# Graph layer: full float32 products, edge statistics kept on chip, first loads on another queue, sliced weight splits

**Profiler page.** One profiled execution on the slowest core, in us unless ns is written; L12 is line 12 of the kernel. 1 busy time (PEld: TensorE's weight loads), 2 busy tenths in 40 slices (PEclk: granted clock), 3 DMA queues, 4 the chain that ended last, 5 costly groups with the idle time before them and its releaser, 6 DMA issues.

```text
span 2525.3 us, 24642 instructions
## 1 busy us (share of the span) xinstructions
PE 2274.4 (90%) x9830; PEld 1779.0 (70%) x9830; DVE 824.6 (33%) x1575; ACT 492.2 (19%) x829; POOL 439.2 (17%) x105
## 2 busy tenths in 40 slices
PE   1899775998994899989999998999999999999998
PEld 0577564776773777767877776866777777777777
DVE  6998535443343611122221215712111111111111
ACT  2896442310111221122221222200000000000000
POOL 4000102222220220210212200231222232222220
PEclk9999897999997899999999998998999999999999
DMA  3001322113112221212322223100001100000002
GB/s 92 27 33 69 97 91 102 61 53 99 42 58 92 87 80 50 76 48 96 112 74 82 69 67 127 43 34 0 34 33 45 55 33 33 33 33 33 33 33 81
DMA packets 52931, 154.27 MB, mean 61 GB/s; under 512 B 3340, under 2 KB 3797, under 8 KB 52713
## 3 DMA queue, kind: packets, MB, share of 16 engines
q1 hardware_dynamic: 36998, 90.09, 10.9%
q0 software_dynamic: 15840, 62.92, 7.2%
HBM read 124.27 MB, written 28.73 MB: 61 GB/s over the span
## 4 chain that ended last, share of the span: by engine, by line
PE 68%; DMA 18%; DVE 8%; ACT 2%; issue 2%; SPq 1%; DVEq 0%; ACTq 0%
PE ps L1053 58%; DMA x_d<-xo 7%; DMA a<-counts_d 5%; PE ps L1134 3%; PE ps L1136 2%; ACT a_hi L570 2%; PE ps L1064 2%; DMA xin<-x_d 2%; DVE hot_k L723 1%; PE ps L1249 1%; DVE counts L732 1%; DVE xo L934 1%; DMA bias<-lstm_b 1%; DVE xin L830 1%; PE ps L1166 1%
## 5 line engine op out<-in xcount | busy, mean ns | idle before, releaser
L1053 PE MATMUL ps<-w_hi,xt_hi 128*125 128x512 f32 x2560 | 1033.6, 404 | 49.5 <-DVE xt_lo L876 26.8
L1053 PE MATMUL ps<-w_lo,xt_hi 128*125 128x512 f32 x2560 | 1017.4, 397 | 0.0
L1053 PE MATMUL ps<-w_hi,xt_lo 128*125 128x512 f32 x2560 | 1015.7, 397 | 0.0
L1053 PEld LDWEIGHTS ps<-w_hi,xt_hi 128*125 128x125 f32 x2560 | 480.3, 188 | 174.5 <-issue 46.1
L1053 PEld LDWEIGHTS ps<-w_hi,xt_lo 128*125 128x125 f32 x2560 | 479.2, 187 | 121.7
L1053 PEld LDWEIGHTS ps<-w_lo,xt_hi 128*125 128x125 f32 x2560 | 479.8, 187 | 112.3
L996 DVE SCALAR_TENSOR_TENSOR acc<-ps,lg,acc 125x512 f32<-125x512 f32 x160 | 120.1, 751 | 743.4 <-PE ps L1053 742.8
L461 POOL TENSOR_TENSOR w_lo<-w_raw,w_hi 128x4096 fp32r<-128x4096 f32 x31 | 280.5, 9049 | 11.1 <-issue 8.5
L1134 PE MATMUL ps<-z_hi,a_hi 125*125 125x512 f32 x400 | 166.2, 415 | 37.1 <-ACT a_hi L570 35.4
L459 POOL CAST w_hi<-w_raw 128x4096 fp32r<-128x4096 f32 x31 | 111.9, 3609 | 313.7 <-DMA w_raw<-expert_w 137.5
L570 ACT ACTIVATE a_hi<-a 125x1250 fp32r<-125x1250 uint16 x40 | 102.6, 2565 | 326.7 <-DMA a<-counts_d 326.7
(11 more groups left out here) (138 smaller groups left out, 1425.8 us busy)
## 6 DMA issues: line engine op xcount, KB each, us to landing
w_raw<-expert_w POOLq DMA_DIRECT2D x16, 2048.0 KB, 8.6
x_d<-xo SPq DMA_DIRECT2D x60, 250.0 KB
w_raw<-lstm_w POOLq DMA_DIRECT2D x6, 2048.0 KB, 11.2
a<-counts_d SPq DMA_DIRECT2D x40, 305.2 KB
xo<-x_d SPq DMA_DIRECT2D x40, 250.0 KB
xin<-x_d SPq DMA_DIRECT2D x18, 500.0 KB
w_raw<-sage_wn POOLq DMA_DIRECT2D x4, 2048.0 KB, 10.6
w_raw<-sage_ws POOLq DMA_DIRECT2D x4, 2048.0 KB, 11.6
```

Source lines behind the costliest of these rows:

```text
L1053: last = mm(dst[0:P, :], xt[:, t, k, :], w[i][:, k, :], start=k == 0 and n == 0, stop=k == KC - 1 and n == 2)
```

**Old kernel.**

| what | us |
|---|---|
| time, median of 3 runs (lowest to highest) | 2540.47 (2538.39 to 2544.73) |
| span of the profiled execution, from its first to its last instruction | 2525.3 |
| PE busy / weight loads busy in that span | 2274.4 / 1779.0 |
| DVE / ACT / POOL busy | 824.6 / 492.2 / 439.2 |

**Computes.**

```python
def _L0_gnn_ref(x, edge_index, W, b):
    n = x.shape[0]
    loops = jnp.arange(n, dtype=edge_index.dtype)
    src = jnp.concatenate([edge_index[0], loops])
    dst = jnp.concatenate([edge_index[1], loops])
    deg = jax.ops.segment_sum(jnp.ones_like(dst, dtype=x.dtype), dst, num_segments=n)
    dinv = jnp.where(deg > 0, jax.lax.rsqrt(deg), jnp.zeros_like(deg))
    norm = dinv[src] * dinv[dst]
    h = x @ W
    msg = h[src] * norm[:, None]
    return jax.nn.relu(jax.ops.segment_sum(msg, dst, num_segments=n) + b)

x = x + _L0_gnn_ref(_layernorm(x, axis=-1), edge_index, L0_gnn_W, L0_gnn_b)
x = x + _L0_ffn_ref(_layernorm(x)[None], ...)[0]      # a gated layer
x = x + _L1_gnn_ref(_layernorm(x), src, dst, ...)     # two SAGE layers
x = x + _L1_ffn_ref(_layernorm(x)[None], ...)[0]      # eight experts
```

**Modification.**

- The first layer's product is one float32 matmul per chunk (`xt_f` by `w_raw`), 160 in all, in the place of three matmuls on high and low parts. The low part of the transposed rows on VectorE and the split of these two weight halves on GpSimd are gone.
- The minima and spans of the groups are spread over the partitions by a matmul of ones with diagonal matrices, into PSUM, and no longer go through DRAM. The block number of an edge's source is one scaled conversion to an integer in the place of nine compare-and-add steps.
- The first tile of rows and the two halves of the first weights are issued by ScalarE at its start, not by SyncE behind the statistics.
- Every later weight split goes in eight slices of a chunk, the cast of one slice ahead of the subtraction of the one before; it was one cast and one subtraction of the whole half.

```diff
+        xt_f = at("xt_f", [128, TILES, KC, P], F32, XT0)
...
-            sp.wait_ge(stat_ready, 1)
-            with nc.allow_non_contiguous_dma(reason="160 numbers"):
-                for i, t in enumerate((gmin, gspan)):
-                    sp.dma_start(stat_d[i].rearrange("(a g) -> g a", a=2), t[:]).then_inc(stat_out, 16)
-            sp.wait_ge(stat_out, 32)
-            sp.dma_start(base_b[:], stat_d[0].partition_broadcast(P)).then_inc(stat_in, 16)
-            sp.dma_start(base_r[:], stat_d[0:1, :]).then_inc(stat_in, 16)
-            sp.dma_start(span_r[:], stat_d[1:2, :]).then_inc(stat_in, 16)
-            for t in range(TILES):
-                if t:
-
-                    sp.wait_ge(y_ready, t)
+            for t in range(1, TILES):
+                sp.wait_ge(y_ready, t)
                 sp.dma_start(xin[0][:], x_t[t]).then_inc(x_landed, 16)
-                if t == 0:
-
-                    for h in range(HALVES):
-                        sp.dma_start(w_raw[h][:], gcn_w[:, h * HALF:(h + 1) * HALF].rearrange("(k p) n -> p k n", p=128))\
-                            .then_inc(gcn_w_landed[h], 16)
...
             def split(n, i):
 
-                nc.gpsimd.tensor_copy(w_hi[i][:], w_raw[i][:]).then_inc(w_hi_made, 1)
-                pool.wait_ge(w_hi_made, n + 1)
-                nc.gpsimd.tensor_tensor(out=w_lo[i][:], in0=w_raw[i][:], in1=w_hi[i][:].bitcast(F32),
-                                        op=ALU.subtract).then_inc(w_ready, 1)
+                for k in range(KC + 1):
+                    if k < KC:
+                        nc.gpsimd.tensor_copy(w_hi[i][:, k], w_raw[i][:, k]).then_inc(w_hi_made, 1)
+                    if k:
+
+                        pool.wait_ge(w_hi_made, (n - N_LSTM) * KC + k)
+                        last = nc.gpsimd.tensor_tensor(out=w_lo[i][:, k - 1], in0=w_raw[i][:, k - 1],
+                                                       in1=w_hi[i][:, k - 1].bitcast(F32), op=ALU.subtract)
+                last.then_inc(w_ready, 1)
...
-            pool.wait_ge(gcn_w_landed[0], 16)
-            split(0, 0)
...
+            for h in range(HALVES):
+                pool.wait_ge(gcn_w_landed[h], 16)
+                pool.sem_inc(w_ready, 1)
...
+            act.dma_start(xin[0][:], x_t[0]).then_inc(x_landed, 16)
+            for h in range(HALVES):
+                act.dma_start(w_raw[h][:], gcn_w[:, h * HALF:(h + 1) * HALF].rearrange("(k p) n -> p k n", p=128))\
+                    .then_inc(gcn_w_landed[h], 16)
             act.wait_ge(const_done, 2)
...
-                    act.activation(xt_hi[:, t, 4 * g:4 * g + 4, :].rearrange("p k n -> p (k n)"),
-                                   t_ps[g][:, 0:4 * P], ACT.Copy).then_inc(t_hi, 1)
+                    act.activation(xt_f[:, t, 4 * g:4 * g + 4, :].rearrange("p k n -> p (k n)"),
+                                   t_ps[g][:, 0:4 * P], ACT.Copy).then_inc(t_free, 1)
...
+            for i, stat in enumerate((gmin, gspan)):
+                for a in range(2):
+                    last = V.tensor_scalar(stat_g[:, i, 80 * a:80 * a + 80], ident[0:80, 0:80], stat[:, a:a + 1], None, ALU.mult)
+            last.then_inc(stat_ready, 1)
+
+            step(V.tensor_scalar(blk_i[:], src_i[:], 1.0 / P, -(P // 2) / P, ALU.mult, ALU.add))
...
-                if q in (PER_TILE - 3, PER_TILE - 2):
-                    g = q - (PER_TILE - 3)
-                    dve.wait_ge(t_hi, 2 * t + g + 1)
-                    V.tensor_tensor(out=xt_lo[:, t, 4 * g:4 * g + 4, :].rearrange("p k n -> p (k n)"), in0=t_ps[g][:, 0:4 * P],
-                                    in1=xt_hi[:, t, 4 * g:4 * g + 4, :].rearrange("p k n -> p (k n)").bitcast(F32),
-                                    op=ALU.subtract).then_inc(t_free, 1)
...
+            pe.wait_ge(stat_ready, 1)
+            mm(stat_ps[0:P, 0:2 * GROUPS], ones_g[:], stat_g[:].rearrange("p i g -> p (i g)"), start=True, stop=True).then_inc(stat_done, 1)
...
-                        last = products(p_bank(t - 2, h), t - 2, h, k)
+                        last = mm(p_bank(t - 2, h)[0:P, :], xt_f[:, t - 2, k, :], w_raw[h][:, k, :], start=k == 0, stop=k == KC - 1)
```

More of the change, by code:

```diff
@@ L77, in build @@
         alo_d = dram("alo_d", [TILES, 2, P, TILES * P // 2])
-        stat_d = dram("stat_d", [2, GROUPS])
         def rows(ap):
@@ L124, in build @@
         src_p = at("src_p", [P, CHUNKS], F32, o)
-        src_b = at("src_b", [P, CHUNKS], F32, o + 1280)
+        stat_g = at("stat_g", [80, 2, GROUPS], F32, o + 1280)
         key = at("key", [P, CHUNKS], F32, o + 2560)
@@ L133, in build @@
         gdst = at("gdst", [80, 2, 2 * P], I32, o + 7424)
-        base_b = at("base_b", [P, GROUPS], F32, o + 10880)
-        base_r = at("base_r", [1, GROUPS], F32, o + 11520)
-        span_r = at("span_r", [1, GROUPS], F32, o + 12160)
+        blk_i = at("blk_i", [P, CHUNKS], I32, o + 10880)
+        base_r = at("base_r", [1, GROUPS], F32, o + 12160)
         addr = at("addr", [1, GROUPS], I32, o + 12800)
@@ L173, in build @@
         ones = at("ones", [P, 1], F32, C0 + 544)
+        ones_g = at("ones_g", [80, P], F32, S0 + 12576)
         dinv = at("dinv", [P, TILES], F32, C0 + 576)
@@ L186, in build @@
         ps = [ctx.enter_context(nc.psum_tensor(f"ps{i}", [128, 512], F32)) for i in range(8)]
-        t_ps, p_ps, hist_ps, deg_ps = ps[0:2], ps[2:5], ps[5:8], ps[7]
+        t_ps, p_ps, hist_ps, deg_ps, stat_ps = ps[0:2], ps[2:5], ps[5:8], ps[7], ps[4]
         def p_bank(t, h):
@@ L199, in build @@
         t_free = sem("t_free")
-        t_hi = sem("t_hi")
         p_full = sem("p_full")
@@ L204, in build @@
         edges_in = sem("edges_in")
-        stat_out = sem("stat_out")
         stat_ready = sem("stat_ready")
-        stat_in = sem("stat_in")
+        stat_done = sem("stat_done")
         iota_done = sem("iota_done")
@@ L237, in build @@
         w_hi_made = sem("w_hi_made")
-        part_hi_made = sem("part_hi_made")
-        part_ready = sem("part_ready")
         w_ready = sem("w_ready")
@@ L682, in _ @@
             step(V.tensor_tensor(gspan[:], gspan[:], gmin[:], ALU.subtract))
-            dve.sem_inc(stat_ready, 1)
             dve.wait_ge(iota_done, 3)
+            V.memset(ones_g[:], 1.0)
+            V.memset(ones[:], 1.0).then_inc(const_done, 1)
             V.tensor_scalar(ident[:], iota[:, 0:P], row_no[:], None, ALU.is_equal).then_inc(const_done, 1)
[L686 to L694, removed]
+            dve.wait_ge(const_done, 2)
+            for i, stat in enumerate((gmin, gspan)):
[3 more added lines that the diff above has]
+            step(V.tensor_scalar(blk_i[:], src_i[:], 1.0 / P, -(P // 2) / P, ALU.mult, ALU.add))
+            V.scalar_tensor_tensor(src_p[:], blk_i[:], float(-P), src_i[:], ALU.mult, ALU.add)
+            step(V.scalar_tensor_tensor(key[:], dst_i[:], float(TILES), blk_i[:], ALU.mult, ALU.add))
+            dve.wait_ge(stat_done, 1)
             step(V.scalar_tensor_tensor(
-                key[:].rearrange("p (g c) -> p g c", c=2), base_b[:].unsqueeze(2).to_broadcast([P, GROUPS, 2]),
+                key[:].rearrange("p (g c) -> p g c", c=2), stat_ps[0:P, 0:GROUPS].unsqueeze(2).to_broadcast([P, GROUPS, 2]),
                 float(-TILES), key[:].rearrange("p (g c) -> p g c", c=2), ALU.mult, ALU.add))
-            step(V.reduce_max(rnd[:, 0:1], span_r[:], AX.X))
+            V.tensor_copy(base_r[:], stat_ps[0:1, 0:GROUPS])
+            step(V.reduce_max(rnd[:, 0:1], stat_ps[0:1, GROUPS:2 * GROUPS], AX.X))
             step(V.tensor_scalar(over_r[:], steps_r[:], rnd[:, 0:1], 1.0, ALU.is_le, ALU.add, accum_out=rnd[:, 1:2]))
@@ L1077, in degrees @@
                 last.then_inc(deg_done, 1)
-            pe.wait_ge(const_done, 2)
+            pe.wait_ge(stat_ready, 1)
+            mm(stat_ps[0:P, 0:2 * GROUPS], ones_g[:], stat_g[:].rearrange("p i g -> p (i g)"), start=True, stop=True).then_inc(stat_done, 1)
             pe.wait_ge(rounds_ready, 1)
@@ L1095, in _ @@
                             pe.wait_ge(t_free, 2 * (t - 1))
-                        if t == 2 and h == 1 and k == 0:
-                            pe.wait_ge(part_ready, 1)
-                        if t == 2 and k == h * (KC // 2):
+                        if t == 2 and k == 0:
                             pe.wait_ge(w_ready, h + 1)
```

**Effect.** Change in run time: -2.9%.

The changed kernel takes 2461.9 us (median of 4 runs, 2457.6 to 2472.7), the kernel before 2539.4 us (4 runs, 2536.7 to 2544.7). The ratio is 0.9705, with a 95% interval from 0.9669 to 0.9741: faster by 2.6 to 3.3%, 77.6 us in the medians.

A forecast was written before the change was run, and what follows sets the result against it. It took the first stage as bound by VectorE held up to about 62 us, then VectorE and TensorE close together; 2540.5 - 38 (start) + 11 + 4 (products) + 0 (slices) = 2517 us, range 2496 to 2685.

The forecast's parts named there:

- Sliced splits of later weights lie off the path: 0.: Later weight splits on GpSimd, after the first layer: cutting them into slices was priced at 0 us.
- The start gets shorter: 38 us.: Start of the first layer: 11 us, 26 us and 1 us go, 38 us gained, all on the path.
- The 26 us that were to go with the first splits: First layer, from the step awaiting statistics to the second tile's statistics: 45 us shrink to about 19, so 26 go.
- the 11 us ahead of that step: First layer's start: without the trip to DRAM the step at 24.3 us comes at about 13 us, 11 us earlier.
- Eight tile steps of 18.3 us, 11 us more, and 4 us at the end.: First layer's float32 products: TensorE bounds tile steps of 18.3 us, 11 us more, plus about 4 us after the last group.
- The clock stays at half under float32 matmuls: First layer's products: at half clock eight tile steps take about 35 us, the tail 28 more; about 2680 us; slower 0.28.

**Why the prediction found the direction and missed the size.**

The main cause of the measured gain is the slicing of the later weight splits, which the prediction priced at nothing. With the slices undone in the changed kernel it took 2512.6 us instead of 2461.9; with the slices alone in the old kernel it took 2487.2 us instead of 2536.9. That is 50 us of 75.

- **"Sliced splits of later weights lie off the path: 0."** This step failed. It set the split aside as work beside the path and left out what a split does to VectorE while it runs. A GpSimd subtraction of a whole weight half takes 9 us, and a VectorE normalization, product or sum that starts under it ends only just after it: 8.40 us instead of 0.81 in one case, with TensorE idle for 8.67 us behind it. Added up over the trace of the kernel before, the VectorE instructions after the first layer that run over 0.7 us longer than the median of their kind hold 91 us of excess; in the changed kernel it is 12 us. With subtractions of 9.1, 4.7 and 1.3 us in the changed kernel (one, two and eight slices) the excess is 93, 63 and 12 us, and the time 2512.6, 2484.7 and 2461.9 us. The Trainium skill states such a rule on the page "SBUF — State Buffer", section "Who interferes with whom": VectorE and GpSimd share a pair of ports, for which a VectorE instruction competes when it runs in a mode that takes both port pairs, or reads two tensors in SBUF while GpSimd reads there; whoever issues first has the pair for the whole instruction while the other blocks. The trace agrees: each of the 19 held-up instructions behind these 91 us ended 0.3 to 0.6 us after a GpSimd split instruction, a subtraction or a cast.
- **The sign was in the prediction's own evidence.** It had seen a VectorE step of the first layer take 8.47 us under such a subtraction, and counted that stall as a cost of the first splits only. The same subtraction runs 29 times more after 340 us. That VectorE is 33% busy said nothing against it: in the gated layer a sum sits between a load and a store that wait for each other, and the chain of waits of the kernel before, 540 to 625 us, has the stalled sum on the path (the 3.57 us step stood under the cast, the 9.44 us one under the subtraction):

```profile
547.73 3.57 DVE tmp L931
...
551.32 9.44 DVE xo L934
...
560.77 3.91 DMA x_d<-xo
```

- **Why 91 us of excess gave 50.** This is open: no run takes the stalls one by one, and that the others fell where the path ran elsewhere is a guess. The traces show where the time went. With whole splits put back in the changed kernel it is 0.4 us behind at the first aggregation, 22 us at the end of the gated layer, 54 us at the end of the SAGE layers and 54 us at the end of the program. TensorE's clock may have a share: for the same 9672 matmuls TensorE was busy 2298.3 us at a mean granted clock of 0.959 with whole splits and 2285.8 us at 0.966 with slices, but in the old kernel the slices took only 3 us off (2274.4 to 2271.3 us). In the expert stage no stall over 0.7 us occurs: the accumulation there reads PSUM and one SBUF tensor, and its mean is 751 ns in both kernels.
- **"The start gets shorter: 38 us."** The mechanism was right, the size was not: 30 us by the third tile's statistics (55.7 instead of 86.0 us). The 26 us that were to go with the first splits did go: from the step that waited for the edge statistics to the second tile's row statistics it took 18.8 us, where it had been 45. But of the 11 us ahead of that step only 3.4 came. It was to come at 13 us and came at 20.9, because the two weight halves and the first rows now load beside the edge lists, whose last one took 14.9 us to land where it took 4.4. With the weights issued behind the edge lists that step came at 14.7 us. The float32 products alone, which take the first splits away, brought the first aggregation 9.5 us forward and 2536.9 down to 2521.8 us.
- **"Eight tile steps of 18.3 us, 11 us more, and 4 us at the end."** This held. From the third to the tenth tile a step took (182.7 - 55.7) / 7 = 18.1 us, where it had been 17.0 in the same stretch of the kernel before, and a product 0.86 us; the lead of 30 us had shrunk to 20 us at the last group (201.0 instead of 221.3 us) and to 15.7 us at the first aggregation.
- **"The clock stays at half under float32 matmuls", about 2680 us.** This did not happen: the granted clock was 1.00 from 60 to 200 us. 1.00 is the higher of its two levels (2.4 GHz), 0.50 the lower (1.2 GHz). Products met the lower one only at the two ends. The first took 1.71 us by the chain of waits, as TensorE came out of a stretch from 40 to 48 us in which it was busy 58% of the time at a granted clock of 0.50. And from 226 to 230 us the clock was 0.65 on average, behind twenty matmuls of one column for the degree sums, and the last eight products took 8.68 / 8 = 1.09 us each. The chance of 0.28 for slower and the reach of the range to 2685 rested on this rival alone; below the forecast the range left 21 us, and 55 were needed.

The parts, by medians: slices 50.7 us, float32 products 15.1 us, and for statistics on chip with early loads 2521.8 - 2512.6 = 9.2 us. The last is a difference of two medians and no run has it by itself, so the three add up to 75.0 us by construction; that the slices gave nearly the same in the old kernel, 49.7 us, agrees with the parts adding up.

The rest of the prediction's sum came out better than its terms. With whole splits put back the change still gained 2536.9 - 2512.6 = 24.3 us by medians, about the 23 us forecast. In the traces it gained only 15.3 us up to the first aggregation (234.6 instead of 249.9 us) and 15.5 us over the whole span (2509.8 instead of 2525.3). The other 9 us are the difference between one traced execution and a median: the traced span of the kernel before is 11.6 us under its median time, that of the other 2.8 us. So that the sum without the slices met the median is in part luck.

**What to carry to other kernels.**

Before a piece of GpSimd work is called off the path, compare the mean and the longest duration of VectorE instructions with their median: a median of 0.69 us beside a mean of 1.95 us on one shape is a stall that no wait of VectorE shows, since the instruction counts as busy. Where it coincides with a long GpSimd instruction, cut that instruction into slices; here GpSimd took longer in sum (14.5 instead of 12.7 us a half) and the kernel became 50 us faster. Slices shorten a stall but do not bound it: with the weights issued behind the edge lists one sum (`xo<-tmp,xo`, usually 0.69 us) took 6.22 us across four sliced subtractions. And do not start large loads beside the small ones that the first step needs: here that put the first layer 6 us later in the trace, though the difference in total time, 5.2 us, is not clear of the scatter.

**What the runs showed of the hardware that was not expected.**

- A held-up VectorE instruction is one that reads two tensors in SBUF (`xo<-tmp,xo`, 9.42 us instead of 0.69), or a normalization (8.40 instead of 0.81), a scaling (`xo<-tmp`, 2.83 instead of 0.43) or a one-hot comparison (8.47 instead of 0.25) from SBUF to SBUF. Those that read PSUM (`acc<-ps,lg,acc`, 0.75 us), or that take or finish the row statistics, kept their times under the same splits. The hold goes both ways: a GpSimd subtraction of a slice that met a running normalization took 1.72 us instead of 1.26.
- Float32 products of 128 rows by 512 columns ran at the full granted clock, 0.86 us each, both in turn with one-hot matmuls and by themselves (1.00 from 201 to 222 us). Those of 8 rows in the expert stage, under which TensorE was busy for all of 1698 to 1724 us in the kernel before, stood at 0.50 there. No run here separates the number of rows from the other differences.
- The small edge lists, issued within a microsecond of 4 MB of weights on another queue, and of the first rows, landed 10.5 us later than without them (14.9 instead of 4.4 us for the last); beside the rows alone it took 8.7 us. The Trainium skill says on the page "DMA: Bandwidth & Descriptors", section "Queues, rings and completion order", that each transfer engine takes turns between the queues, a packet of several descriptors at a time; the delay fits that, but no run here shows the turns.
